# Sharing the ball stage's sums of squares between two engines, and taking the gate stage's first statistics in the scatter's tail

### What does this kernel compute?

```python
# third layer, node part: rows of 256 values, one norm per node
h = mobius_add(h, b_ball, c)
h_tan = jax.nn.relu(logmap0(h, c))     # needs the norm of h
h = expmap0(h_tan, c)                  # needs the norm of relu(h)
return project(h, c)
...
# fourth layer, behind the edges
agg = jax.ops.segment_sum(msg, dst, num_segments=x.shape[0])
out = agg + x 
mu = jnp.mean(out, axis=-1, keepdims=True)
var = jnp.var(out, axis=-1, keepdims=True)   # the first norm's statistics
out = (out - mu) * jax.lax.rsqrt(var + EPS) * gamma + beta
...
x = _layernorm(x + out)                # the second norm of the gate node phase
```

### What does the change do?

Two independent edits. In the ball node phase the squares of the Relu rows of windows 0 to 12 are taken by VectorE, behind its own loop over the windows, with a multiply-and-reduce into the same column `r2`; ScalarE keeps windows 13 to 19. In the gate layer VectorE takes the statistics (`bn_stats`) of window w in the scatter's tail, one step after the window's last accumulation, and the node phase's `stats` only aggregates them in its first use (`s` is 0).

```diff
--- before.py
+++ after.py
@@ -1341,6 +1341,9 @@
     with ctx:
         def tmp(name, shape, dt=FP32):
             return ctx.enter_context(nc.sbuf_tensor(name, shape, dt))
+        DVE_SUMS = 13
+        ACT_SUMS = tuple(range(DVE_SUMS, W))
+        r2_part = sem("n2_r2_part")
         mx = tmp("n2_mx", [P, W, D])
         uT = tmp("n2_uT", [P, 2, D])
         junk = tmp("n2_junk", [P, 2, D])
@@ -1502,7 +1505,13 @@
                     V.tensor_scalar(part[:, w % 2, :], bball[:, :], S["d2"][:, w:w + 1], None, ALU.mult).then_inc(combined, 1)
                     dve.wait_ge(combined, 2 * W + w + 1)
                     V.scalar_tensor_tensor(mx[:, w, :], mx[:, w, :], S["d1"][:, w:w + 1], part[:, w % 2, :], ALU.mult, ALU.add).then_inc(h_in, 1)
-                dve.wait_ge(r2_in, W)
+                for n, w in enumerate(range(DVE_SUMS)):
+                    dve.wait_ge(relu_in, w + 1)
+                    dve.wait_ge(r2_part, n - 1) if n > 1 else dve.wait_ge(mxn2_in, W)
+                    V.tensor_tensor_reduce(out=njunk[:, n % 2, :], in0=k.agg[:, w, 0:D], in1=k.agg[:, w, 0:D], scale=1.0, scalar=0.0,
+                                           op0=ALU.mult, op1=ALU.add, accum_out=S["r2"][:, w:w + 1]).then_inc(r2_part, 1)
+                dve.wait_ge(r2_part, DVE_SUMS)
+                dve.wait_ge(r2_in, len(ACT_SUMS))
 
                 by_scalar(8)
                 ts("xn", "xn", MIN_NORM, None, ALU.max)
@@ -1634,9 +1643,9 @@
                     wait(act, hn2_in, w - 1)
                     square_sum(w, mx[:, w, :], "hn2").then_inc(hn2_in, 1)
                     function(k.agg[:, w, 0:D], mx[:, w, :], ACT.Relu).then_inc(relu_in, 1)
-                for w in range(W):
+                for n, w in enumerate(ACT_SUMS):
                     act.wait_ge(relu_in, w + 1)
-                    wait(act, r2_in, w - 1) if w else act.wait_ge(hn2_in, W)
+                    wait(act, r2_in, n - 1) if n else act.wait_ge(hn2_in, W)
                     square_sum(w, k.agg[:, w, 0:D], "r2").then_inc(r2_in, 1)
                 act.wait_ge(args_ready, 8)
                 function(v("xn"), v("hn2"), ACT.Sqrt)
@@ -1805,11 +1814,20 @@
                 message(NG - 1, (NG - 1) % 2)
                 split_low(NG - 2, NG - 2)
                 split_low(NG - 1, NG - 1)
+                def statistics(w):
+
+                    dve.wait_ge(added, NG + w)
+                    V.bn_stats(k.stats[:, w, :], k.agg[:, w, 0:D])
+
                 for s in range(NG, STEPS):
                     one_hots(nc, k, s, s % R, hot, hot_ready)
                     accumulate(nc, k, dve, s - 3, there(s, 0), seg[(s - 3) % 2], D, summed, added)
+                    if s - 3 >= NG:
+                        statistics(s - 3 - NG)
                 for s in range(STEPS - 3, STEPS):
                     accumulate(nc, k, dve, s, there(s + 3, 0), seg[s % 2], D, summed, added)
+                    statistics(s - NG)
+                statistics(W - 1)
 
             @block.tensor
             def _(pe):
@@ -1923,10 +1941,12 @@
                 link = Chain(dve, ch)
 
                 def stats(g, s, ready):
-                    for w in range(g * Q, (g + 1) * Q):
-                        link.count(V.bn_stats(k.stats[:, w, :], k.agg[:, w, 0:D]))
+                    if s:
+                        for w in range(g * Q, (g + 1) * Q):
+                            link.count(V.bn_stats(k.stats[:, w, :], k.agg[:, w, 0:D]))
                     for n, w in enumerate(range(g * Q, (g + 1) * Q)):
-                        link.wait(Q - 1 - n)
+                        if s:
+                            link.wait(Q - 1 - n)
                         last = V.bn_aggr(mv[s][:, w, :], k.stats[:, w, :])
                     last.then_inc(ready, 1)
```

### Where does the old version spend its time?

The page is one execution under the profiler, slowest core; times in us unless marked ns, Lnnn a source line. Parts: engine busy times, 40 slices in busy tenths (PEclk is TensorE's granted clock), DMA queues, the critical chain, the costliest instruction groups (busy, mean ns, idle before and its releaser), DMA issues. The chain is left out here.

```text
span 4236.7 us, 97073 instructions
## 1 busy us (share of the span) xinstructions
PE 3675.3 (87%) x19251; PEld 3108.9 (73%) x19252; DVE 2941.6 (69%) x9798; ACT 1708.9 (40%) x5135; POOL 2484.7 (59%) x2653
## 2 busy tenths in 40 slices
PE   8989989899999999785777777754999999999995
PEld 6777777677777777574656566642999999999994
DVE  5544444566666566786777787776788888888887
ACT  1111111122222112683555555556555555555552
POOL 7777777457777777004777777711554444454442
PEclk9999999999999999997999999987999999999996
DMA  8888887348777777003333333301666666666661
GB/s 250 263 252 244 243 236 233 118 143 234 234 234 233 228 232 227 4 1 93 107 106 107 106 106 106 106 23 67 176 172 174 173 173 172 174 173 172 174 173 56
DMA packets 435411, 687.95 MB, mean 162 GB/s; under 512 B 72912, under 2 KB 331179, under 8 KB 435115
## 3 DMA queue, kind: packets, MB, share of 16 engines
q0 software_dynamic: 142048, 415.74, 35.7%
q1 hardware_dynamic: 247995, 227.86, 17.3%
q10 hardware_dynamic: 45072, 41.05, 2.8%
HBM read 630.27 MB, written 54.08 MB: 162 GB/s over the span
## 5 line engine op out<-in xcount | busy, mean ns | idle before, releaser
L271 POOL DMA_INDIRECT l_rows<-p_table,l_idx x626 | 594.4, 950 | 607.0 <-ACT l_idx L258 505.5
L271 POOL DMA_INDIRECT l_rows<-x_table,l_idx x664 | 629.7, 948 | 259.5 <-issue 173.6
L278 DVE TENSOR_SCALAR l_hot<-iota,rel_t 128x128 f32<-128x128 f32 (+1 forms) x2664 | 676.3, 303 | 71.5 <-issue 65.0
L271 POOL DMA_INDIRECT l_rows<-h_table,l_idx x626 | 605.7, 968 | 202.9 <-issue 158.2
L271 POOL DMA_INDIRECT l_rows<-in_x,l_idx x626 | 594.2, 949 | 194.6 <-issue 189.4
L286 DVE TENSOR_TENSOR agg<-agg,l_seg 128x257 f32 (+1 forms) x1328 | 554.4, 417 | 188.6 <-issue 129.9
L1850 PE MATMUL l_p_core<-w,l_hidT 128*128 128x256 f32 x2504 | 590.8, 378 | 0.0
L1322 PE MATMUL l_seg<-l_rows,l_hot 128*128 128x257 f32 x1328 | 380.2, 412 | 209.2 <-DVE agg L286 181.5
L1850 PEld LDWEIGHTS l_p_core<-w,l_hidT 128*128 128x128 f32 x2504 | 473.9, 189 | 63.3
L539 PE MATMUL l_prod<-we,l_attr 128*128 128x256 f32 x1878 | 459.4, 381 | 4.6 <-issue 4.6
L839 PE MATMUL l_prod<-we,l_attr 128*128 128x256 f32 x1878 | 458.8, 380 | 0.0
(11 more groups left out here) (332 smaller groups left out, 7719.8 us busy)
## 6 DMA issues: line engine op xcount, KB each, us to landing
l_attr<-in_ea SPq DMA_DIRECT2D x626, 192.0 KB, 3.1
e_table<-l_made ACTq DMA_DIRECT2D x313, 128.0 KB
l_made<-e_table SPq DMA_DIRECT2D x313, 128.0 KB
l_attr<-in_ea SPq DMA_DIRECT2D x626, 64.0 KB
l_rows<-x_table,l_idx POOLq DMA_INDIRECT x664, 2.8
l_rows<-in_x,l_idx POOLq DMA_INDIRECT x626, 3.9
l_rows<-h_table,l_idx POOLq DMA_INDIRECT x626
l_rows<-p_table,l_idx POOLq DMA_INDIRECT x626
```

The source lines that it names most:

```text
L271: nc.gpsimd.indirect_dma_start(rows[:, j, e, :], None, table, bass.IndirectOffsetOnAxis(idx[:, j, e:e + 1], 0)).then_inc(gathered[j], 16)
L278: last = nc.vector.tensor_scalar(hot[:, j, e, :], k.iota[:, :], col(k.rel_t, s * G + e), None, ALU.is_equal)
```

### How long did it take before?

| what | before |
|---|---|
| median of three runs | 4250.02 us |
| the profiled execution's own time | 4238.49 us |
| its span in the profile | 4236.7 us |
| busy share: TensorE, VectorE, ScalarE, GpSimd | 87%, 69%, 40%, 59% |
| ball node phase, from its first instruction to the first `r2` square | 2807.4 to 2891.3 us |
| last accumulation of the scatter | starts at 4193.11 us |
| gate node phase, first VectorE instruction | 4194.50 us |
| ScalarE's table load of that phase | 1.28 us from 4194.44 us |

### Faster or slower?

About level: a run takes 0.35% less time than it did.

Six runs of each kernel on the first occasion: 4228.79 us with the change (4220.95 to 4234.44), 4244.92 us before (4230.41 to 4251.66), ratio 0.9965 with a 95% interval of 0.995 to 0.998. The change makes the kernel faster by about a third of a per cent on this occasion; the three runs of before that were known ahead of the prediction, with a median of 4250.02 us, lay in the upper part of a wide spread. The profiled execution of the changed kernel took 4224.98 us.

The account below looks back on a forecast made before the run. ScalarE was taken to set the ball stage's end, VectorE to bound the gate node stage. Terms -4.1 - 5.9 + 0.8 + 0.75 = -8.4 us, from 4250.02 us, gave 4242 us, range 4236 to 4247 us.

Parts of the forecast that it names:

- the term of the ball stage: Ball node stage: ScalarE keeps 7 squares, VectorE takes 13 and ends later, near 2895.2 instead of 2899.3; saves 4.1 us.
- the first group: Gate node stage: without ten statistics, the first reciprocal still waits for ScalarE's table load and first root; saves 2.5 us.
- charged 1.55 us: Scatter's tail: 0.05 us in each of 16 steps, 0.8 us, plus 0.75 us for two statistics behind the last accumulation.
- The case for a slower kernel: Tail statistics stand fully between accumulations (16 x 0.35 = 5.6 us) and VectorE's squares run at 1 us each: about 4253 us.

### Why was the prediction wrong, and where it was right?

I had forecast 4242 us, 8.4 us less than a kernel before at 4250.02 us, with a range of 4236 to 4247 us. The first six runs of each gave 4228.79 us against 4244.92 us. On a later occasion the same two kernels gave 4231.42 us (12 runs) and 4241.54 us (17 runs), ratio 0.9976 with an interval of 0.9963 to 0.9989, 10.1 us less. Two steps failed. The base of the sum, 4250.02 us, was 8.5 us above the median of 17 runs of the kernel before on that later occasion (4241.54 us); this alone put the time outside the forecast's range. And the term of the ball stage was too small, because I had the wrong engine as the later one: 4.1 us forecast, 5.2 us measured.

**The main cause of the gain.** Two stretches on the path to the end became shorter, and the profile shows each. In the ball wait, between VectorE's last window update of the ball stage and its first operation behind the squares, there are 5.80 us instead of 10.97 (-5.2), because ScalarE takes 7 squares of 0.40 us instead of 20 ahead of its roots. And the gate node phase takes 36.4 instead of 42.2 us (-5.8), because 20 statistics were taken out of it; VectorE waits at most 0.7 us in it until its last operation, 7.7 us before the end in both kernels. The price of the statistics in the scatter's tail (from VectorE's last pair of `l_low` splits to its first instruction of the gate node phase) is about 1 us at equal clock. The sum is -10 us, or 0.24%. With all 20 squares given back to ScalarE, and the statistics left in the tail, the ball wait was 10.97 us and the node phase 36.50 us; with the squares shared and the gate layer as before, 5.79 and 42.21 us; with the whole change but the statistics taken in both places, the node phase was back at 42.24 us. The two gains are independent of each other. In the times of the whole, each half alone could not be told from no change (ratios 0.9994 and 0.9993, intervals of about a tenth of a per cent on either side); only the two together can. The 16.1 us of the first occasion are more than these stages; the rest is not shown to come from the change.

**The ball stage: the wait was right, the later engine was wrong.** That ScalarE's 20 squares set the end before, and that moving 13 of them shortens the wait, was right. I had expected 4.1 us of it, because VectorE with its 13 squares would be the later engine. It is the earlier one where it counts. It ends its squares at 2892.23, ScalarE its own at 2891.39, but ScalarE must then load a table for the root, 1.28 us to 2892.68, and the roots start at 2892.69, 0.46 us behind VectorE's end. The load is in the path in both kernels, so every square taken off ScalarE counts in full: 13 x 0.40 = 5.2 us. The term that I had left out is this load. With a split of ten and ten the wait was 6.99 us, 1.19 us more for three squares more on ScalarE, though VectorE then ended 1.04 us earlier in it. A 14th square on VectorE would gain about 0.1 us by these rows, an estimate that was not tried, as VectorE would then end last. The load starts without waiting for VectorE's sums, at 2891.40, 0.83 us before those end; the wait stands at the root behind it. The Trainium skill, ScalarE: Activation LUTs, section What ACT_TABLE_LOAD costs, states about 1283 ns for the load, which the rows here show, and about 1380 ns of drain for each switch. Here the load starts about 0.01 us behind the end of the last accumulator read and the root 0.01 us behind the load, so these rows show no such drain, and the measurement decides.

**The gate node phase: right.** I had counted 5.9 us: 2.5 us for the first group, which still has to wait for ScalarE's table load and root, and 3.4 us for the rest. Measured: the first reciprocal comes 1.55 instead of 4.05 us into the phase, 2.5 us, and the phase as a whole gains 5.76 us (its length goes from 42.20 to 36.44 us).

**The tail: the charge was near, but the clock was missing from it.** I had charged 1.55 us, and the first profile of each kernel showed -1.5 us instead. TensorE's clock made that difference. The eight profiled executions, of the kernel before (two), of the changed kernel (two) and of the four variants:

| statistics in the tail | tail at 1.2 GHz for most of it | tail mostly at 2.4 GHz |
|---|---|---|
| no | 27.81, 27.97 us | 24.85 us |
| yes | 28.50, 28.97, 29.16 us | 26.30, 26.74 us |

Both levels occur with the statistics and without them, so the change doesn't set the clock. In the execution after the change the clock had in fact risen by 4165.40, ahead of the first statistic at 4165.90. At 1.2 GHz the statistics cost 28.88 - 27.89 = 1.0 us between the means; at 2.4 GHz at most 1.5 to 1.9 us, as the two tails with statistics also had a slow stretch at their start. Of this, 0.65 us stands behind the last accumulation: from its start to the next phase there are 2.04 us instead of 1.39. At 1.2 GHz the rest, about 0.35 us over all steps where I had charged 0.8, fits into VectorE's waits as I had argued; at 2.4 GHz VectorE, statistics included, is busy for 15.80 of 16.00 us and sets the step. The case for a slower kernel, 4253 us, did not come: VectorE's squares followed each other every 0.35 us, not every 1 us, and the steps cost 0.35 us in all, not 5.6. Its sum was off as well: its own terms (4.3 us more in the ball stage, 5.9 us less in the node phase, 5.6 and 0.75 us more in the tail) give about 4254.8 us.

The Trainium skill, TensorE: Matmul & The Clock Gate, section What's actually happening, says that the hardware looks at TensorE's activity in a rhythm of its own, which does not start anew with the kernel, so that one kernel meets it differently from run to run. The table agrees in that one kernel, the changed one, had tails of 26.30 and 26.74 us in two executions, with slow stretches of different lengths (mean granted clock 0.92 and 0.85). Read with that rule, the level in a tail would be luck of the execution; the runs show only that it isn't set by the statistics. Three tails without and five with statistics are too few to tell small differences in how often each level comes.

**The base and the range: hung on one number.** This is the step that put the forecast outside its range. I took 4250.02 us as the time of the kernel before and 6.7 us as its spread. Its median on three occasions was 4244.92, 4239.06 and 4241.54 us, and single runs went from 4226.75 to 4251.73 us. The profiled execution, which I had beside the three runs, had already taken 4238.49 us, below all of them. With 4241.5 us as the base my -8.4 us would have given 4233 us: 8.5 of the 13.2 us between 4242 and 4228.79. The terms of the sum were 1.5 us short together, partly by luck, since the ball stage was 1.1 us too small and the tail 0.5 us too dear; the last 3 us lie within the spread. With every term right, 4250.02 us would still have given 4240 us.

The spread does not come from the changed code. In the eight profiled executions the ball node phase starts anywhere from 2804.67 to 2821.91 us, 17 us apart, after code that all of them share, while the ball wait and the gate node phase repeat within 0.1 us. The second layer brings most of it: VectorE's first instruction of the first layer's node phase starts at 826.5 to 827.5 us in all eight, that of the second layer's at 1722.0 to 1734.4 us, and ScalarE's first of the third layer's edge phase at 1937.6 to 1955.3 us. From there to the ball node phase it is 864.9 to 867.1 us in all of them, and between the ball wait and the tail 1262.3 to 1267.4 us. The 16.1 us of the first occasion hold some of that spread as well, as far as is known: the later occasion and the sum over the stages both give 10, and its ratio, 0.9976, lies within the first one's interval too. Why the second layer varies was not tried.

The odds leaned on no measurable change, 0.53 to 0.43, for a sum that stood just at 0.2%. Both comparisons have the middle of the ratio beyond 0.2%; the interval of the later one, 0.9963 to 0.9989, reaches below it.

### What carries over to other kernels?

When work is split between two engines, add to each side what that engine must still do before the common next step: here a table load of 1.28 us behind ScalarE's squares, which made ScalarE the later one although VectorE ended its share later. An engine's idle time in one stage is a good place for work from a stage in which it is the bound, and its price should be counted at both clock levels of TensorE, since the idle time shrinks with the faster one: in 16 us of the tail without statistics VectorE was busy for 11.13 us at 1.2 GHz and for 12.74 us at 2.4 GHz. Before a forecast of an absolute time, take every time of the kernel before that is at hand, the profiled execution's too. For a change of a quarter of a per cent, read the stages, which repeat within 0.1 us, and take the time of the whole only from many runs on more than one occasion.

### What did the runs show of the hardware that I had not expected?

The tail's clock can stay at either of its two levels under nearly the same load. In the execution before, TensorE ran at 1.2 GHz through the 16 us from 4171 and was recorded as busy for 14.97 of them; with only the squares of the ball stage shared, the same loop ran at 2.4 GHz and was busy for 11.15 of 16 us, and kept that clock. The level of the clock was worth 3.0 us in a tail without statistics (27.89 against 24.85, one execution) and about 2.4 us in one with them (28.88 against 26.52), more than the 1.0 us that the change itself cost there at equal clock.
